# New slots for the projection and feed-forward parts of stage 2 in an eight-core scan and feed-forward kernel

**Profiler page.** How to read it: one execution, slowest core, us unless ns; L and a number is a source line. 1 busy time by engine, 2 the same in 40 slices (tenths; PEclk the granted TensorE clock), 3 DMA queues, 4 the chain that set the end, 5 groups by cost and what they waited for, 6 DMA issues and landing times.

```text
span 2409.4 us, 34913 instructions; the slowest of 8 cores (2372.0 to 2409.4 us)
## 1 busy us (share of the span) xinstructions
PE 1894.9 (79%) x9270; PEld 901.7 (37%) x9270; DVE 1870.3 (78%) x2048; ACT 1551.4 (64%) x2553; POOL 1319.7 (55%) x1118
## 2 busy tenths in 40 slices
PE   6358776566578878668889888898896989897998
PEld 2123332222234333223444444444443444443444
DVE  1379877778898967678889889987898999886352
ACT  2289878778576798778545587786445767442650
POOL 1148665657566554346666666666675766772000
PEclk9678888877589998889999999999998999998999
DMA  9889999997786577876667544645654465655443
GB/s 152 187 244 243 215 254 227 204 233 201 253 259 194 167 237 221 229 238 186 176 199 227 167 122 126 164 126 147 209 193 147 125 160 147 156 189 177 149 140 123
DMA packets 298126, 452.56 MB, mean 188 GB/s; under 512 B 157552, under 2 KB 201968, under 8 KB 297456
## 3 DMA queue, kind: packets, MB, share of 16 engines
q1 hardware_dynamic: 294640, 429.22, 59.8%
q0 software_dynamic: 3296, 21.10, 7.0%
HBM read 386.81 MB, written 82.44 MB: 195 GB/s over the span
## 4 chain that ended last, share of the span: by engine, by line
PE 37%; DVE 18%; DMA 14%; ACT 12%; issue 10%; DVEq 5%; SPq 4%; POOL 1%; ACTq 0%; POOLq 0%
DVE H_t L1410 11%; PE ps L1566 8%; PE ps L1592 5%; PE ps L1510 5%; PE u_ps L1618 4%; ACT a_t L1051 3%; PE y_ps L1603 3%; PE ps L1494 3%; DMA sz_s<-szev 3%; PE ps L1578 3%; PE u_ps L1566 2%; ACT L1186 2%; DMA xt<-x 2%; DMA wI<-win_s 2%; DMA win_s<-wx 1%
## 5 line engine op out<-in xcount | busy, mean ns | idle before, releaser
L1012 POOL TENSOR_TENSOR hc<-H_t,Cb 128x512 bf16<-128x512 f32 x1024 | 1231.7, 1208 | 822.7 <-DVE H_t L1410 786.2
L1410 DVE TENSOR_TENSOR_SCAN H_t<-a_t,h_state,u_ps 128x512 f32<-128x512 f32 x1024 | 1255.0, 1264 | 127.4 <-PE u_ps L1618 84.9
L1051 ACT ACTIVATE a_t<-dtb,A_all 128x512 f32<-128x512 bf16 x1024 | 680.3, 713 | 167.3 <-DVE H_t L1410 166.8
L1618 PE MATMUL u_ps<-diag,wT 128*128 128x256 bf16 x2048 | 336.2, 291 | 270.0 <-DVE H_t L1410 268.9
L1566 PE MATMUL ps<-wF,xqF 128*128 128x512 fp8e4 x1736 | 428.3, 395 | 62.4 <-ACT gu L1119 39.5
L1603 PE MATMUL y_ps<-hc,ident 128*128 128x512 bf16 x1024 | 329.6, 406 | 58.1 <-POOL hc L1012 34.8
L1618 PEld LDWEIGHTS u_ps<-diag,wT 128*128 128x128 bf16 x2048 | 197.9, 102 | 468.4 <-issue 373.4
L1566 PEld LDWEIGHTS ps<-wF,xqF 128*128 128x128 bf16 x1736 | 171.8, 101 | 264.3 <-issue 96.6
L1494 PE MATMUL ps<-xs,wF 128*128 128x512 bf16 x1024 | 251.1, 390 | 3.4 <-ACT szev L1113 2.3
L1045 ACT COPY h_state<-H_t 128x2 f32<-128x2 f32 x384 | 72.0, 187 | 244.9 <-DVE H_t L1410 243.4
L1510 PE MATMUL ps<-xnF,wI 128*128 128x512 bf16 x768 | 196.5, 404 | 30.3 <-DMA wI<-win_s 23.5
(11 more groups left out here) (147 smaller groups left out, 1710.1 us busy)
## 6 DMA issues: line engine op xcount, KB each, us to landing
wF<-wq_s SPq DMA_DIRECT2D x192, 512.0 KB, 3.9
pf<-w_g SPq DMA_DIRECT2D x64, 512.0 KB, 8.8
pf<-w_u SPq DMA_DIRECT2D x64, 512.0 KB, 7.8
wF<-wout_s SPq DMA_DIRECT2D x64, 512.0 KB, 4.7
wF<-wdt_s SPq DMA_DIRECT2D x62, 512.0 KB, 5.3
wI<-win_s SPq DMA_DIRECT2D x112, 256.0 KB, 5.4
xt<-w_d SPq DMA_DIRECT2D x43, 512.0 KB, 5.7
xt<-x SPq DMA_DIRECT2D x28, 512.0 KB, 6.4
```

The source lines that it names most:

```text
L1012: gp.tensor_tensor(blk(hc, t % RC), blk(H_t, t % RH), blk(Cb, t % N), ALU.mult).then_inc(s_hc, 1)
L1051: sc.activation(blk(a_t, tau % RA), blk(dtb, k % 3), ACTF.Exp, scale=A_all[:, tau % SL:tau % SL + 1]).then_inc(s_exp, 1)
L1410: ve.tensor_tensor_scan(blk(H_t, tau % RH), blk(a_t, tau % RA), u_tile(tau), h_state[:, at:at + 1], ALU.mult, ALU.add).then_inc(s_scan, 1)
L1618: m = te.matmul(u_ps[:, at:at + 256], blk(wT[k % 3], b, 128), diag[:, dg:dg + 256], start=True, stop=True)
```

**Timings so far.**

| what | value |
|---|---|
| median of 3 runs | 2402.29 us |
| lowest run | 2397.55 us |
| profiled execution's own time | 2411.22 us |
| its span, slowest core (core 3) | 2409.4 us |
| spans of the 8 cores | 2372.0 to 2409.4 us |
| PE, DVE, ACT, POOL busy | 1894.9, 1870.3, 1551.4, 1319.7 us |
| stage 2 (scans 512 to 767) | about 1198 to 1687 us |
| stage 3 (scans 768 to 1023) | about 1687 to 2181 us |

**Computes.**

```python
def attn(x):                      # on layernorm(x)
    x_ssm, z = split(x @ W_in.T)
    A = -exp(A_log)
    B, C = x_ssm @ W_B.T, x_ssm @ W_C.T
    dt = softplus(x_ssm @ W_dt.T + b_dt)
    h = exp(min(dt * A, 20)) * h + dt * B * x_ssm      # over time, per channel and state
    y = sum_n(h * C) + x_ssm * D
    return (y * silu(z)) @ W_out.T * sigmoid(output_gate)

def ffn(x):                       # on layernorm(x)
    # bitlinear: activations rounded to 8 bits per token, weights to {-1, 0, 1} * scale
    gate = silu(bitlinear(x, w_gate))
    return bitlinear(gate * bitlinear(x, w_up), w_down)

x = x + attn(layernorm(x))
x = x + ffn(layernorm(x))
```

**Change tried.** For stages 0 and 1 nothing changes. In stage 2 the counts per block (`nx`, `nf`) are no longer used for the `x`/`z` and the feed-forward streams; both get explicit (start, width, items) entries. The orders within the streams stay the same. The last eight-part z group moves from slots 208 to 223 to slots 144 to 159, between the two gate/up halves; the second gate/up half moves from slots 144 to 207 to slots 160 to 223; the x parts are at slots 32 to 81 instead of 32 to 95; the second output half is at slots 54 to 69 instead of 64 to 79. The first gate/up half (80 to 143) and the first down half (224 to 255) keep their ranges. In stage 3 only the second output half moves, from slot 48 to slot 54.

```diff
-        more = xz[:nx[c]]
+        more = xz[:nx[c]] if ch < 2 else []
         xz = xz[nx[c]:]
@@
         streams[1].extend(spread(t0 + c * N, N, more))
-        if ch < NCH - 1:
+        if ch < 2:
             streams[2].extend(spread(t0 + c * N, N, ffn[:nf[c]]))
             ffn = ffn[nf[c]:]
+    p = ch - 1
+    if ch == 2:
+        for start, width, items in ((0, 28, d_parts(p - 1, 1)), (28, 18, o_parts(p, 0)),
+                                    (54, 16, o_parts(p, 1)), (80, 64, gu_parts(p, 0)),
+                                    (160, 64, gu_parts(p, 1)), (224, 32, d_parts(p, 0))):
+            streams[2].extend(spread(t0 + start, width, items))
+        xz = xz_parts(ch + 1)
+        for start, width, n in ((32, 14, 3), (46, 8, 3), (64, 18, 10), (88, 56, 4),
+                                (144, 16, 8), (164, 56, 4)):
+            streams[1].extend(spread(t0 + start, width, xz[:n]))
+            xz = xz[n:]
     if ch == NCH - 1:
-        p = ch - 1
         for start, width, items in ((0, 28, d_parts(p - 1, 1)), (28, 18, o_parts(p, 0)),
-                                    (48, 16, o_parts(p, 1)), (72, 56, gu_parts(p, 0)),
+                                    (54, 16, o_parts(p, 1)), (72, 56, gu_parts(p, 0)),
```

**Outcome.** The edit cost 0.59% of the run time.

The changed kernel is slower: ratio 1.0059 to the kernel before, 95% interval 1.0040 to 1.0078, with medians of 2412.71 us against 2399.12 us over 21 runs each. That is 14 us (0.0059 x 2399), between 10 and 19 by the interval.

What follows compares the result with a forecast made beforehand. VectorE and TensorE, both near full in fixed order, were the bound; only waits could be won. 7 - 2 - 2 + 1 gave 4 us, with smoother x parts about 6: 2402.3 to 2396 us, range 2380 to 2412.

Steps and rivals of the forecast that it cites:

- The old place of the z burst costs 7 to 8 us: Stage 2, 1626 to 1656 us: eight z parts meeting the turn of feed-forward half 1 cost 7 to 8 us; gain 7.
- The burst costs 2 us at its new place: Stage 2, eight z parts before the turn of half 0: perhaps 2 us lost if their last stores meet that turn.
- A little for the smoother x parts: Stage 2, x parts: a little gain, taking the forecast gain from 4 us to about 6 us.
- The second turn, now close to the end of the stage, costs 2 us: Stage 2, about slot 240: the turn of half 1 meets the loads of C for the next chunk; charged 2 us.
- the way to a slower kernel: Second turn lands late; down parts and C of stage 3 wait 10 to 15 us in TensorE's order, about 2412 us.
- Six slots later in stage 3 is worth 0 to 2 us: Stage 3, 1810 to 1841 us: the output half six slots later gains 0 to 2 us.

**Why the prediction was wrong.**

The main cause of the measured 14 us is the new placing of the first 96 slots of stage 2, which the prediction had put down as a small gain. Lengths here are medians of the 8 cores in one profile each; a block is 16 slots of stage 2, from one eviction of `y` to the next, and the z burst is the group of eight z parts in a row. Stage 2 grew from 497.3 to 508.4 us. Up to slot 99 it grew by 11.0 us (183.4 to 194.4 for these six blocks), and from there on it came out even (314.0 to 313.9). Made alone in the kernel before, the new slots of x and of the second output half lengthened the stage by 4.9 us, those of the down parts and the first output half by 3.9, and the move of the z burst and the other z parts with the second gate/up half by 2.7. With this last part alone the whole kernel was no slower (ratio 0.9994, 0.9961 to 1.0027). With the first slots as changed and the burst back at the end, the six blocks still took 191.6 us. Neither of the other two parts alone could be told from the kernel before by its whole time (the down parts and first output half: ratio 1.0011, 0.9975 to 1.0046; x and the second output half: one execution of 2387.97 us), and the first 96 slots were not changed all together without the rest.

- "The old place of the z burst costs 7 to 8 us" was right, nearly in size. The blocks that held it went from 64.0 to 57.5 us, and VectorE's idle time in them from 11.9 to 2.8 us on core 1. But it was not the turn itself that the burst met there: the turn was issued behind the waits, and what stood in the burst were the two stores of quantised products ahead of it.
- "The burst costs 2 us at its new place" was the mis-sized term. The two blocks there went from 66.0 to 70.8 us and the three behind them from 90.5 to 93.5 us, 7.8 us in all; with the burst moved alone it was 6.0. The forecast took the turn of half 0 (quantised products coming back transposed) for the danger. The trace has that turn issued at 1516 us on core 1, behind the waits. Two things hold the z stores in the new burst. One is a loop: a z matmul waits for a bank, the bank for the eviction, the eviction for the store of an earlier pair, and the store stands in SyncE's list behind a weight load that waits for a z matmul (3.9 us). With the z stores two slots earlier in that list the two blocks fell from 70.8 to 65.5 us, of which the stage kept 1.8, and the whole kernel was not measurably faster (ratio to before 1.0045, against 1.0059). The other was in the old burst as well: the pair of 1 MB stores of quantised products, at slots 217 and 219 before and 152 and 154 after. Behind them single DMA issues hold SyncE for 2.2 to 6.0 us, where the median is 0.32 us; on core 1 that load took 2.86 us to issue, on top of its wait. What these stores cost in the burst no run shows. Between the halves the burst also has no gate/up part beside it to give VectorE work: 55.0 us busy in 72.3, where the kernel before had 60.8 in 65.9. Why the three blocks behind it take 3.0 us more was not followed to a wait.
- "A little for the smoother x parts", a gain of 2 us, was the step that failed. No row of slots 0 to 96 had been read for it, and the new slots of the output halves and the down parts had no term at all. In the kernel before, nine x parts in slots 48 to 62 kept TensorE busy while VectorE normalised the first output half, and the norm of the second (slots 83 to 95) filled VectorE beside the first gate/up parts: 34.7 us busy in 36.0. After the change this norm stands at slots 74 to 86, beside eight x parts in slots 74 to 82. On core 1 the block from slot 67 to 83 then had 6.5 us more work on VectorE and 6.0 us more on TensorE, and went from 29.6 to 37.1 us. The next lost 7.4 us of VectorE's work but only 1.5 us of its length: it kept 27.3 us in 34.5, with 4.0 us of waits in its gate/up evictions and 2.1 us on `y_ps`. Over the three blocks from slot 51 VectorE's work was nearly the same (89.6 and 90.1 us), and 8.5 us of idle time appeared, 5.9 of it in the last. With only the x parts and the second output half moved, the block from slot 67 to 83 took the same 37.1 us; with only these two put back, the old 29.6. Part of the last block's length is the z part moved from slot 96 to 91: with the z parts and gate/up alone moved it was 2.0 us longer.
- Slots that look harmless count too. The first output half ended two slots earlier (45 against 47) and the last down part one. That alone made the block from slot 3 to 19 2.1 us longer and the one from slot 51 to 67 3.4 us. In the second, on core 1, the norm waits 2.0 us for ScalarE, and TensorE 7.5 us for scans, up to 3.5 at a time (5.0 and 1.9 before); the first was not followed to a wait.
- A wait of TensorE can cost more than its own length, since the matmuls behind it can run at the lower clock. After the change, on core 1, VectorE ran the last norm's reduction straight into the eviction of `y`, TensorE waited 2.06 us for it, and the next eight matmuls took 3.56 us where the eight after them took 1.89:

```profile
1354.62 1.89 PE L1576 MATMUL ps<-wF,xqF 128*128 128x512 fp8e4 x8
1358.57 0.59 PE L1613 MATMUL y_ps<-hc,ident 128*128 128x512 bf16 x2 [2.06 <-DVE ysum L1411]
1359.76 0.66 PE L1628 MATMUL u_ps<-diag,wT 128*128 128x256 bf16 x4 [0.60 <-DVE H_t L1420]
1360.21 3.56 PE L1504 MATMUL ps<-xs,wF 128*128 128x512 bf16 x8
1363.60 1.89 PE L1576 MATMUL ps<-wF,xqF 128*128 128x512 fp8e4 x8
```

  This does not explain the loss. The granted clock of that block (slots 83 to 99) is 0.95 after and before: there too TensorE waited once for 3.48 us, and eight matmuls behind it took 3.09 us. The block from slot 51 to 67 fell from 1.00 to 0.90 (TensorE waits there 8.4 us for scans, 5.0 before) and the two of the new burst from 0.95 to 0.88, but the two of the old burst rose from 0.97 to 1.00. Over the whole of stage 2 (core 1, before and after) the clock came out the same:

```profile
1200.00:1696.20 496.20, 440.85 (x2261) 217.76 (x2260) 437.48 (x465) 336.32 (x581) 322.45 (x273) 0.97 0.55 162
```
```profile
1197.90:1709.30 511.40, 445.54 (x2262) 218.24 (x2261) 435.52 (x464) 341.10 (x585) 322.87 (x273) 0.97 0.53 157
```

  TensorE's busy time grew by 4.7 us on this core, and by 1.4 in the median of the 8 (440.4 to 441.8). The two levels are 1.2 and 2.4 GHz. The Trainium skill, "TensorE: Matmul & The Clock Gate", Part 1, gives back-to-back matmuls of 512 columns 426.7 ns apart at the low level and 215.7 ns at the high one, so eight take 3.41 and 1.73 us by an estimate from these figures. Eight of them here took 3.56 and 1.89 us, with the end of the last one in them, which agrees.
- "The second turn, now close to the end of the stage, costs 2 us", and as the way to a slower kernel 10 to 15 us, did not happen: the last block of stage 2 took 32.4 us before and after, and the first three blocks of stage 3 87.5 and 87.1 us. The time of that rival (about 2412 us) was met, but by another cause.
- "Six slots later in stage 3 is worth 0 to 2 us" did not show either: the two blocks there took 70.3 us before and 71.3 after, the stage 470.3 and 470.4. With its old slots kept, the stage took 465.9 to 470.8 us in other kernels, so a gain or loss of 2 us can't be ruled out.

In place of the forecast's terms the blocks give -6.5 for the old burst, +7.8 for the new, and +9.6 for slots 3 to 131, 11 us in stage 2, where a gain of 6 was forecast and the range ended at 2412 us, just under the median.

**What to carry to other kernels.**

When a change re-times a whole stage, price every stretch that it touches, not only the one with the visible hole. With two engines near 90% busy in fixed orders, ask for each moved part what both engines will have to do in those slots. Here a norm and eight matmul parts came together in one block: it grew by 7.5 us, and the block that the norm had left gave only 1.5 back, a loss nearly as large as the 6.5 us that closing the hole had gained. A burst that fills its own buffers and waits for its own stores carries its stall along when it is moved, and so do large stores that stand in it; the place of the small stores in the queue is a cheaper thing to try, though in the whole kernel its effect could not be told here. And a change of 4 us in a kernel of 2400 can't be told from the whole time. Stage lengths on 8 cores do better, but one that nothing had changed still came out between 465.9 and 470.8 us; the surest reading is of single blocks, many of which repeat to some hundredths of a microsecond in the median of the cores.

**What had not been expected of the hardware.**

The block from slot 67 to 83 of stage 2 took between 37.13 and 37.16 us (medians of the cores) in four different kernels in which its parts stand the same, and 29.62 us in four others in which they stand as before. A whole stage repeats less closely, as some of its blocks differ from core to core (the fourth of stage 3: 35.8 to 37.3 us before). The Trainium skill, "Trainium Architecture — The Big Picture", section "Inside one NeuronCore", says that the engines run in parallel on streams of their own and meet only through semaphores; the repetition of the block agrees with it, since where the order and the waits were the same, so was the time.

SyncE can be held by the issue of a DMA itself. Of about 190 plain DMA issues of a core in stage 2 the median took 0.32 us. Before and after the change those of over 2 us, three or four a core and up to 7.2 us, stood within 5 us of a 1 MB store of quantised products, with one exception of 2.3 us. What in such a store holds the issues behind it was not tried.
